# Moving the parameter loads, the zero fill and the bias arithmetic in the first steps of an attention and MoE kernel

**Profile.** The page is one execution under the profiler, slowest core; times in us unless marked ns, Lnnn a source line. Parts: engine busy times, 40 slices in busy tenths (PEclk is TensorE's granted clock), DMA queues, the critical chain, the costliest instruction groups (busy, mean ns, idle before and its releaser), DMA issues. The chain is left out here.

```text
span 1476.1 us, 38306 instructions
## 1 busy us (share of the span) xinstructions
PE 1419.9 (96%) x12957; PEld 1050.7 (71%) x12957; DVE 1208.0 (82%) x3510; ACT 871.5 (59%) x1907; POOL 723.9 (49%) x1133
## 2 busy tenths in 40 slices
PE   7789999999999999999999999999999888999996
PEld 4567777777777777777777777777777555777774
DVE  6668888888888888888888888888888873788887
ACT  3346677777776777777777776677776542222221
POOL 4113455545554455455445554555454441566666
PEclk9989999999999999999999999999999999999998
DMA  7987766766766767667776777777666303545541
GB/s 140 149 235 223 136 120 115 111 112 113 114 115 116 119 116 118 116 115 117 115 115 114 116 116 115 113 114 115 114 108 111 104 25 114 166 138 191 160 147 56
DMA packets 256675, 183.32 MB, mean 124 GB/s; under 512 B 35782, under 2 KB 255113, under 8 KB 256480
## 3 DMA queue, kind: packets, MB, share of 16 engines
q1 hardware_dynamic: 236240, 165.14, 60.5%
q10 hardware_dynamic: 13328, 12.00, 2.9%
q0 software_dynamic: 6912, 3.73, 0.9%
HBM read 55.78 MB, written 38.04 MB: 64 GB/s over the span
## 5 line engine op out<-in xcount | busy, mean ns | idle before, releaser
L1031 DVE TENSOR_REDUCE mx<-bank 128x2 f32<-128x512 f32 (+1 forms) x768 | 510.5, 673 | 137.2 <-PE bank L1513 104.4
L768 ACT ACTIVATE pt<-bank 128x512 f32<-128x512 f32 x768 | 438.4, 597 | 148.7 <-PE bank L1440 127.0
L1476 PE MATMUL bank<-xnT,weff 128*128 128x256 f32 x1024 | 249.6, 387 | 1.3 <-ACT xnT L860 0.8
L554 POOL TENSOR_TENSOR parts<-rest,parts 128x512 bf16<-128x512 f32 x128 | 149.0, 1164 | 195.7 <-ACT parts L785 195.7
L1476 PEld LDWEIGHTS bank<-xnT,weff 128*128 128x128 f32 x1024 | 188.5, 192 | 27.0 <-ACT xnT L860 1.0
L1516 PE MATMUL bank<-stack 96*128 96x256 bf16 x1024 | 198.1, 275 | 7.6 <-DVE mx L1031 7.1
L1438 PE MATMUL bank<-stack 128*128 128x256 bf16 x1024 | 196.9, 273 | 4.9 <-DMA stack<-mT 3.4
L1516 PEld LDWEIGHTS bank<-stack 96*128 96x128 bf16 x1024 | 86.2, 98 | 92.8 <-issue 42.8
L779 ACT ACTIVATE parts<-bank,bqk 128x256 bf16<-128x256 f32 x256 | 107.0, 469 | 65.6 <-PE bank L1476 61.1
L1664 PE MATMUL bank<-eT,ew 128*128 128x320 f32 x512 | 143.2, 433 | 0.8 <-ACT eT L902 0.8
L1440 PE MATMUL bank<-tri,identb 128*128 128x226 bf16 x512 | 133.8, 261 | 0.0
(11 more groups left out here) (170 smaller groups left out, 2677.0 us busy)
## 6 DMA issues: line engine op xcount, KB each, us to landing
stack<-parts SPq DMA_DIRECT2D x384, 128.0 KB, 5.8
stack<-parts SPq DMA_DIRECT2D x768, 64.0 KB, 2.6
slots_scratch<-zeros ACTq DMA_DIRECT2D x16, 650.0 KB, 7.0
xr<-x SPq DMA_DIRECT2D x32, 256.0 KB, 2.9
out<-obuf SPq DMA_DIRECT2D x32, 256.0 KB, 2.3
ew<-w_gate SPq DMA_DIRECT2D x32, 256.0 KB, 3.7
ew<-w_up SPq DMA_DIRECT2D x32, 256.0 KB, 4.8
ew<-w_down SPq DMA_DIRECT2D x32, 256.0 KB, 4.2
```

Of the source, the lines that this page charges most:

```text
L554: pool.tensor_tensor(parts[:, j, 2, :], rest[:, j % 2, :], parts[:, j, 1, :], ALU.subtract).then_inc(lo_ready, 1)
L768: act.activation(pt[:, u % PTR, :], S2[u % 2][:, :], ACT.Exp).then_inc(p_ready, 1)
L1031: dve.reduce_max(dst, src, AX.X).then_inc(s1_read, 1)
L1476: last = pe.matmul(bank[:, t * WIN:(t + 1) * WIN], weff[:, b, c, qk * D + t * P:qk * D + (t + 1) * P], xnT[:, par, c, :], start=(c == 0), ...
```

**Timings so far.**

| | us |
|---|---|
| median of 3 runs | 1475.87 (1475.21 to 1476.41) |
| profiled execution | 1478.02 |
| its span on the core | 1476.1 |
| TensorE matmuls busy | 1419.9 (96%) |
| VectorE busy | 1208.0 (82%) |
| ScalarE busy | 871.5 (59%) |
| GpSimd busy | 723.9 (49%) |

**Computes.**

```python
def mha(x, W_in, b_in, W_out, b_out, mask):         # 16 heads of 16
    q, k, v = split(x @ W_in.T + b_in)
    a = softmax(q k / sqrt(16) + mask)
    return (a v) @ W_out.T + b_out

def attn(x):
    local_out  = mha on windows of 128 of x @ proj_local
    global_out = mha on windows of 256 of x @ proj_global
    w = softmax(fusion_w)
    fused = w[0] * local_out + w[1] * global_out
    return layernorm(fused) * ln_gamma + ln_beta

def ffn(x):                                         # 32 experts, capacity 1.25 T / E
    probs = softmax(x @ w_router); top1 = argmax(probs)
    slot = place of the token in its expert's buffer, or none beyond the capacity
    y = (silu(buf @ w_gate) * (buf @ w_up)) @ w_down
    return x + (gate * y[slot], or 0 where not accepted)

x = x + layernorm(attn(layernorm(x)))
x = x + layernorm(ffn(layernorm(x)))
```

**Patch.**

- The output weights and their biases are loaded in 2 + 2 transfers over all 128 partitions, in step 0 (units 12 and 16), and no longer in 32 transfers of 16 partitions in step 1. They now keep their own order of rows; to match it, the products with v take the heads in another order (same count and sizes).
- The parameter rows (gamma, beta, router) are loaded in step 1, unit 6, not at the start of step 2.
- The zero fill is issued in steps 3 and 4, not in steps 2 and 3.
- The softmax of the fusion weights and the scaling of weights and bias run on GpSimd at the end of step 1, not on VectorE in step 2, unit 12.
- In steps 0 to 2 the local maxima are issued between the two local spreads, not after them.

```diff
--- before.py
+++ after.py
@@ -458,8 +458,11 @@
                     if c:
                         wait_alone(sp, s2_full, nth(c, UNITS, LU - 1))
                     spread_local(0, a, par)
+                if b and num(s) <= 2:
+                    maxima_in(0, b, 1 - par)
+                if a:
                     spread_local(1, a, par)
-                if b:
+                if b and num(s) > 2:
                     maxima_in(0, b, 1 - par)
                 if a:
 
@@ -622,6 +625,26 @@
                     wait(pool, o_ready, back(d, 2))
                     pool.wait_ge(xr_in[1 - par], xr_count(d))
                     pool.tensor_tensor(x1[:, 1 - par, :, :], ybuf[:, :, :], xr[:, 1 - par, :, :], ALU.add).then_inc(x1_ready, 1)
+                if num(s) == 1:
+                    out_bias()
+
+            def out_bias():
+
+                pool.wait_ge(wo_in, 16 * 9)
+                pool.wait_ge(fus_exp, 1)
+                pool.tensor_copy(bvb[:, :, :], bv[:, :].unsqueeze(2).to_broadcast([P, 4, P]))
+                pool.tensor_tensor(fus_m[:, 0:1], fus_e[:, 0:1], fus_e[:, 1:2], ALU.add)
+                pool.drain()
+                pool.tensor_tensor(fus_m[:, 1:2], fus_m[:, 0:1], minus1[:, 0:1], ALU.pow)
+                pool.drain()
+                pool.tensor_tensor(fus_e[:, :], fus_e[:, :], fus_m[:, 1:2].to_broadcast([P, 2]), ALU.mult)
+                pool.drain()
+                for b in range(2):
+                    pool.tensor_tensor(wo[:, 2 * b:2 * b + 2, :], wo[:, 2 * b:2 * b + 2, :],
+                                       fus_e[:, b:b + 1].unsqueeze(2).to_broadcast([P, 2, D]), ALU.mult)
+                    pool.tensor_tensor(bo[:, b, :], bo[:, b, :], fus_e[:, b:b + 1].to_broadcast([P, D]), ALU.mult)
+                pool.drain()
+                pool.tensor_tensor(bias_row[:, :], bo[:, 0, :], bo[:, 1, :], ALU.add).then_inc(wo_ready, 1)
 
             def keep(dst, base, column, row, otherwise, compare=ALU.is_ge):
 
@@ -718,14 +741,11 @@
             for b, c_ in enumerate((bo_l, bo_g)):
                 act.dma_start(bo[:, b, :], c_.partition_broadcast(P)).then_inc(wo_in, 16)
 
-            def out_weights(b, n):
+            def out_weights(b):
 
                 o_, v_ = ((woT_l, bv_l), (woT_g, bv_g))[b]
-                h, half = n // 2, n % 2
-                lo, at = 64 * half + HD * h, 32 * h + HD * half
-                act.dma_start(bv[at:at + HD, 2 * b:2 * b + 2], v_[lo:lo + HD, :]).then_inc(wo_in, 16)
-                act.dma_start(wo[at:at + HD, 2 * b:2 * b + 2, :], o_.rearrange("(c p) n -> p c n", p=P)[lo:lo + HD, :, :]
-                              ).then_inc(wo_in, 16)
+                act.dma_start(bv[:, 2 * b:2 * b + 2], v_).then_inc(wo_in, 16)
+                act.dma_start(wo[:, 2 * b:2 * b + 2, :], o_.rearrange("(c p) n -> p c n", p=P)).then_inc(wo_in, 16)
 
             def other_rows():
                 act.dma_start(gamma_row[:, :], gamma.partition_broadcast(P)).then_inc(wo_in, 16)
@@ -838,12 +858,12 @@
                         if k == 23:
                             act.wait_ge(fus_sem, 1)
                             act.activation(fus_e[:, :], fus[:, :], ACT.Exp, bias=fus_m[:, 0:1]).then_inc(fus_exp, 1)
-                    if s[0] is None and s[1] == 2 and k == 0:
+                    if s[0] is None and s[1] == 1 and k == 6:
                         other_rows()
-                    if s[0] is None and s[1] == 1 and k >= 8:
-                        out_weights((k - 8) // 8, (k - 8) % 8)
-                    if s[0] is None and s[1] in (2, 3) and k < 16 and k % 2 == 1:
-                        zero_slots((s[1] - 2) * 8 + k // 2)
+                    if s[0] is None and s[1] == 0 and k in (12, 16):
+                        out_weights(k // 4 - 3)
+                    if s[0] is None and s[1] in (3, 4) and k < 16 and k % 2 == 1:
+                        zero_slots((s[1] - 3) * 8 + k // 2)
                     if c:
                         exps(k, c)
                     if f and num(s) <= LATE and k == at["xn2"]:
@@ -981,23 +1001,6 @@
 
             spare_rows(0, 0)
 
-            def out_bias():
-
-                dve.wait_ge(wo_in, 16 * 37)
-                dve.wait_ge(fus_exp, 1)
-                dve.tensor_copy(bvb[:, :, :], bv[:, :].unsqueeze(2).to_broadcast([P, 4, P]))
-                dve.reduce_sum(fus_m[:, 1:2], fus_e[:, :], AX.X)
-                dve.drain()
-                dve.reciprocal(fus_m[:, 1:2], fus_m[:, 1:2])
-                dve.drain()
-                dve.tensor_scalar(fus_e[:, :], fus_e[:, :], fus_m[:, 1:2], None, ALU.mult)
-                dve.drain()
-                for b in range(2):
-                    dve.tensor_scalar(wo[:, 2 * b:2 * b + 2, :], wo[:, 2 * b:2 * b + 2, :], fus_e[:, b:b + 1], None, ALU.mult)
-                    dve.tensor_scalar(bo[:, b, :], bo[:, b, :], fus_e[:, b:b + 1], None, ALU.mult)
-                dve.drain()
-                dve.tensor_tensor(bias_row[:, :], bo[:, 0, :], bo[:, 1, :], ALU.add).then_inc(wo_ready, 1)
-
             def add_out_bias():
 
                 dve.wait_ge(bias_ps, 1)
@@ -1182,8 +1185,6 @@
                 first = a and (nxt[0] is not None or nxt[1] < NW)
                 at_x = 1 if num(s) == 0 else at["stats_x"]
                 for k in range(UNITS):
-                    if s[0] is None and s[1] == 2 and k == 12:
-                        out_bias()
                     if s[0] is None and s[1] == 3 and k == 2:
                         add_out_bias()
                     if f and k == at["moments_x1"]:
@@ -1449,10 +1450,9 @@
                     for half in range(2):
                         for j in range(2):
                             for h4 in range(4):
-                                u = 4 * g + 2 * half + h4 // 2
                                 last = pe.matmul(PV[32 * h4:32 * h4 + 32, half * WIN + j * P:half * WIN + (j + 1) * P],
-                                                 v_pad[:, par, j, 0, 8 * g + 4 * half + h4, :],
-                                                 pt[:, u % PTR, (2 * (h4 % 2) + j) * P:(2 * (h4 % 2) + j + 1) * P],
+                                                 v_pad[:, par, j, 0, 8 * g + 2 * h4 + half, :],
+                                                 pt[:, (4 * g + h4) % PTR, (2 * half + j) * P:(2 * half + j + 1) * P],
                                                  start=True, stop=True)
                 else:
                     u0 = LU + 8 * (g - 2)
@@ -1461,8 +1461,8 @@
                         for kb in range(2):
                             for h4 in range(4):
                                 last = pe.matmul(PV[32 * h4:32 * h4 + 32, half * WIN:(half + 1) * WIN],
-                                                 v_pad[:, par, kb, 1, 8 * (g - 2) + 4 * half + h4, :],
-                                                 pt[:, (u0 + 4 * half + h4) % PTR, kb * WIN:(kb + 1) * WIN], start=(kb == 0), stop=(kb == 1))
+                                                 v_pad[:, par, kb, 1, 8 * (g - 2) + 2 * h4 + half, :],
+                                                 pt[:, (u0 + 2 * h4 + half) % PTR, kb * WIN:(kb + 1) * WIN], start=(kb == 0), stop=(kb == 1))
                 last.then_inc(pv_full, 1)
 
             def project(j, a, s, par):
```

**After the run.** The edit hardly moved the run time (-0.21%).

| | before | with the change |
|---|---|---|
| median, us | 1476.69 (15 runs, 1475.21 to 1479.45) | 1473.70 (15 runs, 1469.99 to 1478.12) |
| ratio | 1 | 0.9979, 95% interval 0.9970 to 0.9987 |
| profiled execution / its span, us | 1478.02 / 1476.1 | 1474.24 / 1471.4 |

The change takes 3.1 us off (0.0021 x 1476.69); 11.5 us were forecast, and 1473.7 lies above the range. The runs of the changed kernel spread more widely, and the mean granted clock of a run goes roughly with its time: 0.996 in the fastest, 0.991 in the slowest.

The account below looks back on a forecast made before the run. In the first 110 us the kernel was taken to be bound by what TensorE waits for. Terms: 2.5 + 3.4 + 2.5 + 5 - 1.9 = 11.5 us gained, giving 1464.5 us, between 1459 and 1472 us.

Parts of the forecast that it names:

- the largest term that the prediction counted among the waits: Step 2, TensorE's wait of 3.44 us for the global maxima: moving the zeros to steps 3 and 4 saves 3.4 us.
- The step that failed: Step 2: without zeros the 3.44 us wait goes; later steps keep TensorE busy, so gains should reach the end whole.
- strongest way to end slower: Weights delay first spreads 3.7 us, zeros carry wait and slow clock into step 4, VectorE uncovers next wait: 1479.5 us; slower 0.05.
- Issuing the local maxima between the two local spreads: Step 2, wait of 4.13 us for the local maxima: they leave some 4 us earlier, counted as 2.5 us saved.
- Moving the bias arithmetic from VectorE to GpSimd: Step 2, wait of 2.53 us for a maximum of VectorE: on idle GpSimd the arithmetic costs nothing, saving 2.5 us.
- the low clock of step 2: Two 20 us stretches at 0.83 and 0.74 after the waits: at most 8.6 us lost, 5 counted as regained.
- the first wait: Step 2: TensorE waits 4.13 us for the local maxima, issued behind twelve spreads; 2.5 us of it counted as saved.
- The output weights: Start of step 1: the weights (0.5 MB) compete with the first spreads, half of them costing 1.9 us of delay.

**Why the prediction was wrong.**

The direction was right and the size was not: 11.5 us were forecast, and the time fell by 3.1 us (ratio 0.9979, 0.9970 to 0.9987). The largest single cause is that moving the zero fill of the slot buffer from steps 2 and 3 to steps 3 and 4 moved TensorE's wait for the row maxima with it: of 9.2 us won by the start of step 3, 3.7 us were lost again by the start of step 5, and 3.4 of them are waits for maxima. With the zeros alone moved, the kernel took 1.0008 of the time before (0.9998 to 1.0017), and with all of the change except the zeros, 0.9960 (0.9947 to 0.9973). So the gain comes from the other parts, and the largest term that the prediction counted among the waits was only displaced.

- **The step that failed: that the zeros, out of step 2, take away the wait of 3.44 us for the global maxima and that the gain reaches the end whole, since later steps keep TensorE busy.** In step 2 the wait went, and the start of step 3 came 9.2 us earlier (100.29 against 109.47 us). But 1.43 us of it came back at once, as three short waits for VectorE at the same place; with the zeros alone moved and the bias arithmetic where it was, they stood there too. And steps 3 and 4 then waited 0.68 and 2.71 us for the global maxima, 3.4 us together, so that at the start of step 5 5.4 us were left. The prediction put no such wait into its sum; it named one only in its strongest way to end slower, together with a slow clock in step 4 that did not come (1.00). In each profiled arrangement of the zeros at least one wait of 2 us or more for maxima stands in or right behind a step that carries them: 3.44 us in step 2 before, 2.71 us in step 4 with the change, 4.19 us in step 3 with them back in steps 2 and 3, 3.04 us in step 4 with them alone moved, 2.09 us in step 3 with them spread over three steps, 2.00 us in step 4 and 7.59 us at the start of step 5 with them in the second part of steps 3 and 4. Which step it hits differs even between kernels with the zeros at the same units: with the ten added matmuls it was step 3 (2.14 us) and not step 4. Why is open. And not every wait for maxima is the zeros' doing: in two kernels without zeros in step 2 (the one with the added matmuls and the one with the bias arithmetic back on VectorE) TensorE started the global scores of step 2 1.9 and 2.7 us earlier than with the change, and still behind waits of 0.86 and 0.99 us for the maxima.
- **Why they collide.** The zeros go out on ScalarE's queue, the spreads and the maxima, in order, on SyncE's. Two things are seen. The maxima take longer to arrive: in step 2 TensorE went on 6.2 us after they were issued in the kernel before, within 2.8 us and without a wait when the zeros alone were moved, and 1.5 and 1.7 us after in the two kernels just named, which send no zeros there either. And SyncE's queue issues more slowly: six spreads of step 4 took 7.22 us with zeros and 3.80 us without, twelve took 13.20 and 9.21 us; in the changed kernel with the zeros back in steps 2 and 3 it was 3.81 and 9.38 us again. The Trainium skill, page "DMA: Bandwidth & Descriptors", section "Queues, rings and completion order", says that the queues of SyncE and ScalarE are each a row of rings on the same 16 DMA engines, and that each engine takes turns between the rows. The trace agrees in so far as one queue's transfers are slowed by the other's (6.2 us against 2.8 us at most); how the engines take turns no run here shows.
- **Issuing the local maxima between the two local spreads was to save 2.5 of a wait of 4.13 us.** Mechanism right, size a little off: they went out 4.65 us earlier and were no longer waited for, and the second spread, now behind them, was waited for 2.12 us. So 2.0 us.
- **Moving the bias arithmetic from VectorE to GpSimd was to save 2.5 us.** This was right: the wait of 2.53 us went, and with the arithmetic put back on VectorE it returned with 2.54 us. The time with it put back (0.9990, 0.9974 to 1.0007) can't be told from the change's.
- **Of 8.6 us that the low clock of step 2 cost at most, 5 were to come back.** Too much was counted: from the granted clock of the two stretches of 20 us, (0.18 + 0.08) x 20 = 5.2 us of work were still lost, 3.4 us fewer than before. The rest of the first wait is part of the reason: in four profiled executions TensorE stood idle there for 2.02 to 2.19 us, and the granted clock between 60 and 80 us was 0.82, 0.83, 0.91 and 0.82. Filled with ten matmuls of no use the clock stood at 1.00, and step 3 started another 4.4 us earlier although the scores behind the wait started no sooner; the time was 0.9961 of before (0.9947 to 0.9975). That is one execution, and a clock of 1.00 in step 2 was also seen without the matmuls, with the bias arithmetic back on VectorE, behind waits of 1.45 and 2.54 us. In both of these executions the clock had been down in step 1 instead (0.91 between 40 and 60 us). So the matmuls as the cause are likely, not settled. The runs of the changed kernel spread over 8.1 us, and the mean clocks (0.996 and 0.991) of the fastest and the slowest account for (0.009 x 1478) - (0.004 x 1470) = 7.4 us of it; after which wait the clock falls differs from one execution to the next.
- **The output weights were to delay the first spreads by 1.9 us.** No such delay was seen. The first row scores started at 34.26 us (35.06 before) and step 1 ended no later. The global spreads were waited for 1.59 us at 43.49 us, and the earlier start and shorter waits later in step 1 made that good. Why step 1 started earlier was not tested.

The measured terms up to step 3 come to 2.0 us for the local maxima, 3.4 - 1.4 = 2.0 us for the zeros, 2.5 us for the bias arithmetic and 3.4 us for the clock, 9.9 us against 9.2 us seen; the clock's part, from means over 20 us of one execution, is the coarse one. So 2.3 us of the forecast were missing at step 3, and 3.7 us more went in steps 3 and 4. Between the spans 4.7 us remain, between the profiled times 3.8 us, and between the medians 3.0 us; these profiled executions lie 1.3 and 0.5 us above their medians. What the loads and the order of the maxima are worth apart from each other was not measured. That the kernel without the moved zeros is faster than the whole change is likely but not settled, since the two intervals touch.

**What to carry to other kernels.**

A bulk transfer that is moved away from one wait must be priced at its new place as well: ask what stands in the other queue there and when its data are due, and do not take one step that bears such a load without a wait for proof that the next will. Where a wait can't be removed, look at the granted clock behind it: here, behind a wait of 2.12 us, the work from the first row scores of step 2 to the end of the next eight projection products took 5.9 us, and 3.1 us where the idle time was filled with matmuls and the clock stayed up; so the slow stretch cost more than the wait. Filling the idle time is worth a try, though one execution doesn't prove that it was the filling that kept the clock up.

**What the runs showed of the hardware.**

- The length of an idle time did not tell whether TensorE went on at 2.4 or at 1.2 GHz. Behind 2.53 us of waiting for VectorE in the kernel before, the next eight projection products took 3.37 us; behind 2.54 us at the same place in the changed kernel with the bias arithmetic back on VectorE they took 1.90 us. In the first the clock had been down twice since 60 us (0.83 and 0.74 on average), in the second it had stood at 1.00 since then, after a low stretch in step 1 (0.91). That does not explain it either: in the kernel before with only the zeros moved the clock had been at 1.00 from 70 us to the same wait of 2.53 us, and the products behind it took 3.03 us. What decides is open.
- The same part of a kernel can run at either clock. In step 1, which the ten matmuls added in step 2 do not touch, the products behind a wait of 1.57 us took 3.28 us in that kernel's profiled execution; behind a wait of 1.59 us in the changed kernel they took 1.89 us.
- Zeros of 650 KB a transfer on ScalarE's queue slowed SyncE's queue in two ways. Issuing took 7.22 against 3.80 us for six transfers of 64 KB each. And from the issue of two transfers of 12 KB to the matmul that waits for them it took 6.2 us with zeros in step 2, and at most 2.8 us in the same kernel with the zeros alone moved.
